# A three-layer attention kernel: its first six slots written out call by call

## The diff under test

Each engine's loop over slots becomes `begin()`, a regular `slot(k)` for k = 6 to 15, and `end()`. Calls on units are split into halves (keys by head, values and attention by tile pair, probabilities and statistics by half). In the regular slots and the end the calls stand as before. A wait of the transposes becomes finer: a half waits for its own half of the remainders before it. In `begin()` the order differs. On TensorE the first head of the second keys stands ahead of the first scores, the values of unit 0 ahead of its transposes, and the scores' weights between the transposes. On ScalarE the second stream's cast precedes the first keys' casts, and other casts stand later or between calls. On VectorE remainders, statistics and zeroings move likewise. Cut to the openings of three engines and the changed waits:

```diff
 # VectorE
-                if k == -1:
-                    copy_x0_lo(0)
-                    a_low(0)
...
-                if k in (-1, 0):
-                    copy_x0_lo(k + 2)
...
-                if k in (1, 2):
-                    zero_q_lo(k - 1)
...
+            def begin():
+                copy_x0_lo(0)
+                a_low(0)
+                copy_x0_lo(1)
+                copy_y_lo(0, 0, 1)
+                copy_y_lo(0, 1, 2)
+                zero_q_lo(0)
+                maxima(0)
+                shift(0)
+                copy_y_lo(1, 0, 1)
+                copy_y_lo(1, 1, 2)
+                sum_exps(0)
+                copy_x0_lo(2)
+                invert_sums(0)
+                vr_weights_low(0)
+                maxima(1)
+                vr_weights_low(1)
+                shift(1)
+                copy_y_lo(2, 1, 2)
+                sum_exps(1)
+                invert_sums(1)
+                zero_q_lo(1)
+                copy_pt_lo(0, 0, 1)
+                copy_v_lo(0)
+                copy_pt_lo(0, 1, 2)
+                maxima(2)
+                shift(2)
+                a_low(1)
+                statistics(0, 0)
+                sum_exps(2)
+                statistics(0, 1)
+                copy_pt_lo(1, 0, 1)
+                copy_y_lo(3, 1, 2)
+                invert_sums(2)
...
 # ScalarE
-                if k == -1:
-                    copy_x_hi(1)
...
+                copy_x_hi(0)
+                a_high(0)
+                spread(0)
+                copy_x_hi(1)
+                copy_y_hi(0, 0)
+                copy_y_hi(0, 1)
+                spread(1)
+                copy_y_hi(1, 0)
+                copy_y_hi(1, 1)
+                exp(0)
+                copy_x_hi(2)
+                vr_weights_high(0)
+                copy_x_hi(3)
+                copy_qk(1)
+                vr_weights_high(1)
+                spread(2)
+                copy_y_hi(2, 0)
+                copy_y_hi(2, 1)
+                exp(1)
+                copy_x_hi(4)
+                copy_y0_lo(2)
+                copy_pt_hi(0, 0)
+                copy_v_hi(0)
+                copy_pt_hi(0, 1)
+                a_high(1)
+                spread(3)
+                copy_y_hi(3, 0)
+                copy_x_hi(5)
+                relu(0, 0)
+                relu(0, 1)
+                exp(2)
+                copy_pt_hi(1, 0)
+                copy_y_hi(3, 1)
...
 # TensorE
-                if k == 0:
-                    pe.wait_ge(a_hi_done, 1)
+                if k == 1:
+                    pe.wait_ge(y_hi_copied, h + 1)
+                    pe.wait_ge(y_lo_copied, h + 1)
...
-                        pe.wait_ge(pt_lo_copied, 2 * k)
+                    pe.wait_ge(pt_lo_copied, 2 * (k - 1) + (2 if at_once(k - 1) else half + 1))
...
+                warm_up(3)
+                first_scores_weights()
+                warm_up(2)
+                first_keys()
+                warm_up(3)
+                project_keys(1, 0)
+                scores(0)
+                project_keys(1, 1)
+                affine_weights(1)
+                scores(1)
+                project_keys(2, 0)
+                project_keys(2, 1)
+                project_values(0, 0)
+                project_values(0, 1)
+                subtract_y_high(2, 0)
+                transpose_probs(0, 0)
+                scores_weights(1)
+                transpose_probs(0, 1)
+                scores(2)
...
```

More of the change, by code:

```diff
@@ L217, in tiles @@
             return STREAM_TILES[stream(k)]
-        def over_slots(slot):
-            for k in range(-1, UNITS + 2):
-                slot(k)
         def pe_subtracts(k):
@@ L390, in own_inverses, with normalise @@
                                    ALU.mult).then_inc(rsum_own_done, 1)
-            def normalise(k):
+            def normalise(k, half):
                 nt = tiles(k)
[L395 to L402, removed]
+                own = slice(half * nt, (half + 1) * nt)
+                pool.wait_ge(rsum_own_done, k + 1)
+                if exists(k - 1):
+                    pool.wait_ge(pt_ready[half], k)
+                pool.tensor_tensor(probs[:, half * TILES:half * TILES + nt, :, :],
+                                   expd[:, k % 2, own, :].rearrange("p a (s f) -> p a s f", s=1).to_broadcast([P, nt, SPT, F]),
+                                   rsum_own[:, k % 2, own, :].rearrange("p a (s f) -> p a s f", f=1).to_broadcast([P, nt, SPT, F]),
+                                   ALU.mult).then_inc(probs_done[half], 1)
             def inverse_deviation(k):
@@ L428, in weigh @@
                                    ALU.mult).then_inc(weighed_done, 1)
-            def slot(k):
-                one = k - 1
-                if k == -1:
[L433 to L447, removed]
@@ L449, in _ @@
-            over_slots(slot)
+            def begin():
+                affine_matrices()
+                own_inverses(0)
+                normalise(0, 0)
+                normalise(0, 1)
+                copy_x0_lo(3)
+                copy_x0_lo(4)
+                own_inverses(1)
+                normalise(1, 0)
+                normalise(1, 1)
+                copy_x0_lo(5)
+                own_inverses(2)
+                normalise(2, 0)
+                normalise(2, 1)
+                read_out_weights()
+                inverse_deviation(0)
+                apply_norm(0)
+                own_inverses(3)
+                normalise(3, 0)
+                normalise(3, 1)
+                inverse_deviation(1)
+                apply_norm(1)
+                own_inverses(4)
+                normalise(4, 0)
+                normalise(4, 1)
+                inverse_deviation(2)
+                apply_norm(2)
@@ new lines, in slot, with end @@
+            def slot(k):
+                own_inverses(k - 1)
+                normalise(k - 1, 0)
+                normalise(k - 1, 1)
+                if last_layer(k - 3):
+                    weigh(k - 3)
+                inverse_deviation(k - 3)
+                if not last_layer(k - 3):
+                    apply_norm(k - 3)
+            def end():
+                own_inverses(15)
+                normalise(15, 0)
+                normalise(15, 1)
+                weigh(13)
+                inverse_deviation(13)
+                own_inverses(16)
+                normalise(16, 0)
+                normalise(16, 1)
+                weigh(14)
+                inverse_deviation(14)
+                own_inverses(17)
+                normalise(17, 0)
+                normalise(17, 1)
+                weigh(15)
+                inverse_deviation(15)
+                weigh(16)
+                inverse_deviation(16)
+                inverse_deviation(17)
@@ L451, in _ @@
+            begin()
+            for k in range(FIRST_REGULAR, FIRST_OF_END):
+                slot(k)
+            end()
         @block.scalar
@@ L568, in sum_weighed @@
                 ins.then_inc(dots_done, 1)
-            def slot(k):
-                now, after, one, two = k, k + 1, k - 1, k - 2
-                if k == -1:
[L573 to L590, removed]
-                    copy_x_hi(1)
[L592 to L596, removed]
-                if k == 0:
[L598 to L629, removed]
@@ L631, in _, with begin @@
-            over_slots(slot)
+            def begin():
+                copy_x_hi(0)
[31 more added lines that the diff above has]
+                copy_y_hi(3, 1)
+                copy_y0_lo(3)
+                copy_v_hi(1)
+                copy_pt_hi(1, 1)
+                copy_qk(2)
+                vr_weights_high(2)
+                spread(4)
+                copy_y_hi(4, 0)
+                relu(1, 0)
+                copy_y_hi(4, 1)
+                add_eps(0)
+                negate_means(0)
+                relu(1, 1)
+                exp(3)
+                copy_y0_lo(4)
+                copy_pt_hi(2, 0)
+                copy_pt_hi(2, 1)
+                copy_v_hi(2)
+                spread(5)
+                copy_y_hi(5, 0)
+                a_high(2)
+                add_eps(1)
+                negate_means(1)
+                exp(4)
+                copy_y_hi(5, 1)
+                relu(2, 0)
+                relu(2, 1)
+                copy_y0_lo(5)
+                copy_x_hi(6)
+                copy_pt_hi(3, 0)
+                copy_pt_hi(3, 1)
+                copy_v_hi(3)
+                spread(6)
+                copy_y_hi(6, 0)
+                copy_y_hi(6, 1)
+                add_eps(2)
+                negate_means(2)
+                exp(5)
+                relu(3, 0)
+                relu(3, 1)
+                copy_x_hi(7)
+                copy_pt_hi(4, 0)
+                copy_pt_hi(4, 1)
@@ new lines, in slot, with end @@
+            def slot(k):
+                copy_v_hi(k - 2)
+                spread(k + 1)
+                copy_y_hi(k + 1, 0)
+                copy_y_hi(k + 1, 1)
+                add_eps(k - 3)
+                if not last_layer(k - 3):
```

(332 more changed lines are left out.)

139 lines of the change are left out of this document (12 added, 127 removed).

## What the kernel has to compute

```python
q, k, v = heads(Wq), heads(Wk), heads(Wv)
att = softmax(einsum('bhfd,bhgd->bhfg', q, k) / sqrt(no))
o = einsum('bhfg,bhgd->bhfd', att, v)
o = relu(o + einsum('bfi,oi->bfo', x, Wr))
x = (o - mu) * rsqrt(var + eps) * lnw + lnb        # three times
y = sigmoid(x.reshape(B, -1) @ Wf.T + bf)
```

## The kernel as it stood

| | before |
|---|---|
| median of three runs | 114.67 us (114.20 to 114.84) |
| the profiled execution | 114.64 us |
| span of its slowest core | 112.9 us |
| VectorE (DVE) busy | 104.9 us, 93% |
| TensorE matmuls (PE) busy | 99.6 us, 88% |
| ScalarE (ACT) busy | 93.4 us, 83% |
| GpSimd (POOL) busy | 85.4 us, 76% |

### Its profile

One profiled execution on the slowest core, in us unless ns is written; L12 is line 12 of the kernel. 1 busy time (PEld: TensorE's weight loads), 2 busy tenths in 40 slices (PEclk: granted clock), 3 DMA queues, 4 the chain that ended last, 5 costly groups with the idle time before them and its releaser, 6 DMA issues. The chain is left out here.

```text
span 112.9 us, 3983 instructions; the slowest of 8 cores (111.8 to 112.9 us)
## 1 busy us (share of the span) xinstructions
PE 99.6 (88%) x1412; PEld 79.9 (71%) x1412; DVE 104.9 (93%) x356; ACT 93.4 (83%) x255; POOL 85.4 (76%) x145
## 2 busy tenths in 40 slices
PE   5699799999998999999999999999999997789500
PEld 1236576886978697879798989888797976678400
DVE  5557989999999999999999999999999999989992
ACT  5267998999799998989898898999898987658830
POOL 6650399499999989798687999797999576498390
PEclk9999999999999999999999999999999999999955
DMA  3898000000000000000000000000000000000000
GB/s 86 88 222 292 16 0 6 3 9 0 0 3 6 0 0 6 0 0 6 0 9 3 0 6 0 6 0 0 0 6 0 6 3 3 6 0 0 0 3 0
DMA packets 1408, 2.23 MB, mean 20 GB/s; under 512 B 309, under 2 KB 1005, under 8 KB 1389
## 3 DMA queue, kind: packets, MB, share of 16 engines
q1 hardware_dynamic: 1309, 1.90, 7.5%
q10 hardware_dynamic: 80, 0.09, 0.3%
HBM read 1.99 MB, written 0.00 MB: 18 GB/s over the span
## 5 line engine op out<-in xcount | busy, mean ns | idle before, releaser
L399 POOL TENSOR_TENSOR probs<-expd,rsum_own 120x480 f32<-120x480 f32 (+1 forms) x36 | 32.6, 925 | 1.4
L410 POOL TENSOR_TENSOR rstd<-var_eps,minus_half 120x4 f32<-120x4 f32 (+1 forms) x18 | 17.2, 957 | 7.5 <-ACT var_eps L555 7.4
L985 PE MATMUL s_ps<-y_hi,q_hi 128*128 128x80 f16 x198 | 21.0, 203 | 0.9 <-issue 0.7
L507 ACT ACTIVATE y_hi<-y_ps 128x480 f16<-128x480 f32 (+1 forms) x36 | 18.5, 541 | 3.7 <-PE y_ps L932 2.5
L985 PE MATMUL s_ps<-y_lo,q_hi 128*128 128x80 f16 x198 | 21.0, 203 | 0.0
L416 POOL TENSOR_SCALAR normed<-o_sb,neg_mean,rstd 120x128 f32<-120x128 f32 x44 | 19.3, 453 | 2.1 <-POOL rstd L410 2.1
L725 DVE TENSOR_TENSOR pt_lo<-pt_ps,pt_hi 120x480 f16<-120x480 f32 (+3 forms) x25 | 19.6, 806 | 0.6 <-ACT pt_hi L533 0.5
L985 PEld LDWEIGHTS s_ps<-y_hi,q_hi 128*128 128x128 f16 x198 | 18.2, 100 | 2.6 <-ACT y_hi L507 2.0
L682 DVE TENSOR_TENSOR y_lo<-y_ps,y_hi 128x480 f16<-128x480 f32 (+1 forms) x32 | 18.2, 604 | 1.4 <-ACT y_hi L507 1.4
L985 PEld LDWEIGHTS s_ps<-y_lo,q_hi 128*128 128x128 f16 x198 | 18.2, 100 | 0.3
L533 ACT ACTIVATE pt_hi<-pt_ps 120x480 f16<-120x480 f32 (+1 forms) x36 | 17.6, 554 | 0.0
(11 more groups left out here) (128 smaller groups left out, 304.1 us busy)
## 6 DMA issues: line engine op xcount, KB each, us to landing
w_in<-in_w SPq DMA_DIRECT2D x2, 256.0 KB, 5.9
x_t<-in_x SPq DMA_DIRECT2D x1, 420.0 KB, 6.8
x_t<-in_x SPq DMA_DIRECT2D x2, 120.0 KB, 4.3
x_t<-in_x SPq DMA_DIRECT2D x1, 240.0 KB, 5.5
read_out_in<-in_read_out SPq DMA_DIRECT2D x1, 180.5 KB, 7.1
w_qk_in<-in_w_qk SPq DMA_DIRECT2D x1, 128.0 KB, 2.4
w_vr_in<-in_w_vr SPq DMA_DIRECT2D x1, 128.0 KB, 4.9
x_t<-in_x ACTq DMA_DIRECT2D x1, 90.0 KB, 3.7
```

Source lines behind the costliest of these rows:

```text
L399: pool.tensor_tensor(probs[:, half * TILES:half * TILES + nt, :, :], expd[:, k % 2, own, :].rearrange("p a (s f) -> p a s f", s=1).to_broa ...
L410: pool.tensor_tensor(rstd[:, k % NORM_BUFS, 0:nt], var_eps[:, k % 2, 0:nt], minus_half[:, 0:nt], ALU.pow).then_inc(rstd_done, 1)
L507: act.activation(y_hi[:, h, 0:cols], y_ps[:, h * 512:h * 512 + cols], ACT.Copy).then_inc(y_hi_copied, 1)
L985: ins = pe.matmul(s_ps[:, t * H * F:(t + 1) * H * F], xs, y, start=(s == 0 and m == 0), stop=(s == SPT - 1 and m == len(parts) - 1))
```

## Expected

VectorE was taken to bound the kernel from the first scores on. Idle time of 0.64 + 0.59 + 0.1 = 1.33 us replaces 2.02 us, gaining 0.7 us: 114.0 us, range 113.0 to 114.9 us.

## Measured

New time over old: 0.9935, so faster.

| | before | after |
|---|---|---|
| median of six runs | 114.62 us | 113.88 us |
| ratio to before | 1 | 0.9935 (0.9913 to 0.9957) |
| the profiled execution | 114.64 us | 113.70 us |
| span of its slowest core | 112.9 us | 112.0 us |
| VectorE busy | 104.9 us | 104.8 us |

The account below looks back on a forecast made before the run.

Parts of the forecast that it names:

- That VectorE bounds the kernel from the opening on, and that what it gains there stays: From the first scores on VectorE sets the time; busy throughout 60 to 70 us, its opening lateness remains at the end.
- That two moves into waits carry the gain, and the rest is order: A 0.65 us remainder fills the keys' wait, a 0.69 us zeroing the scores' wait; 0.7 us gained, the rest only order.
- That the wait for the first cast of probabilities would nearly go: VectorE's third early wait, 0.30 us before; of it and of new waits behind it 0.1 us was left.
- That only listed waits count: Three early VectorE waits, 2.02 us in all, become 1.33 us of idle time, and 0.7 us are gained.
- The wait ahead of the first keys' remainder: VectorE's 1.29 us wait falls to 0.64 us; ScalarE's earlier second-stream cast takes 0.59 us, hardly holding up the keys.
- The wait for the first scores: VectorE's 0.43 us wait, plus 0.65 us, plus 0.2 us for the second keys' head, minus 0.69 us zeroing, becomes 0.59 us.
- The way in which it could have been slower, new waits in slots 2 to 5: VectorE waits 0.43 us on ScalarE and GpSimd in each of four slots, 1.7 us: 115.7 us; slower by over 0.5%: 0.14.

## Looking back

### Why the prediction was right, and where it was not

The forecast was 114.0 us by a gain of 0.7 us; measured were 113.88 us and 0.74 us. That the two agree so well is partly luck. The sum took listed waits alone, and had them fall by 0.7 us. From VectorE's first remainder to the maxima of unit 6 (called the opening here; medians over the eight cores) they fell by 0.59 us. Short holds, which the sum did not know, gave 0.30 us more, and behind the opening 0.26 us were given back.

- **That VectorE bounds the kernel from the opening on, and that what it gains there stays.** Right. Its busy time is unchanged (104.9 and 104.8 us), it has no listed wait from 38 to 95 us on any core in either kernel, and of 1.15 us that the maxima of unit 6 start earlier, 0.89 us are left at its last instruction.
- **That two moves into waits carry the gain, and the rest is order.** This is the step that failed. With only these two moves (the second stream's remainder in the wait for the first keys, a zeroing in the wait for the first scores) the kernel was no faster in two runs: ratios 1.0027 (0.9992 to 1.0061) and 1.0018 (0.9978 to 1.0057). The time came back as a wait for the first cast of probabilities, 0.98 us on seven of eight cores in place of some 0.30 us. With the new order, the first scores in front of the second keys, and neither move the ratio was 0.9959 (0.9932 to 0.9985): the order, which the prediction put at nothing, gives about half of the gain, and without it the moves give nothing.
- **That the wait for the first cast of probabilities would nearly go.** It did, but the prediction gave no reason for it beside the two moves. It takes the order: a second zeroing of 0.69 us now stands in front of that cast, and ScalarE makes one cast of inputs ahead of it and no longer two (the rows are below). That one cast of inputs a slot later, on top of the two moves, cut the wait from 0.98 to 0.58 us, but in time no gain is shown (0.9988, 0.9955 to 1.0021).
- **That only listed waits count.** Not in the sum: short holds, in which VectorE waits for its own last result or, too briefly to be listed, for another engine. They cost 1.57 us in the opening before and 1.27 us after, and in the run with order alone they are 0.41 of the 0.44 us that the opening gained.
- **The wait ahead of the first keys' remainder, forecast at 0.64 us.** 0.67 to 0.69 us on five cores: the keys are hardly held up, as forecast. On the other three it is 1.14 to 1.52 us, because ScalarE's cast of the second stream now stands ahead of the keys and waits for that stream's data. Not foreseen; the rows below have one of them.
- **The wait for the first scores, forecast at 0.59 us on account of the second keys in front.** 0.15 to 0.16 us on five cores and 0.76 to 1.05 us on three, whose TensorE was still at half its later pace. With the first scores in front again the kernel took 113.78 us, ratio 0.9916 (0.9886 to 0.9946), not told apart from the change's 0.9935 (0.9913 to 0.9957): on cores at half pace the head in front delays the scores (the wait was 0.29 to 0.54 us without it), and on undisturbed cores it shortens the opening by 0.11 to 0.28 us.
- **The way in which it could have been slower, new waits in slots 2 to 5.** It did not come; from 17 us to unit 6 VectorE has no listed wait in either kernel.

ScalarE ahead of the first cast of probabilities, before (first two rows) and after (the other two), each on the slowest core:

```profile
14.93 0.98 ACT L466 ACTIVATE x<-x_t 128x480 f16<-128x480 f32 x2
16.26 0.82 ACT L533 ACTIVATE pt_hi<-pt_ps 120x360 f16<-120x360 f32 x2
...
14.72 0.59 ACT L486 ACTIVATE x<-x_t 128x480 f16<-128x480 f32 x1
15.67 0.46 ACT L553 ACTIVATE pt_hi<-pt_ps 120x360 f16<-120x360 f32 x1
```

ScalarE after the change, on a core whose second stream arrives late:

```profile
4.71 0.50 ACT L503 ACTIVATE q_hi<-x 128x360 f16<-128x360 f16 x1 [0.20 <-DVE x L751]
5.95 0.60 ACT L486 ACTIVATE x<-x_t 64x480 f16<-64x480 f32 x1 [0.73 <-DMA x_t<-in_x]
6.46 0.80 ACT L527 ACTIVATE y_hi<-y_ps 128x360 f16<-128x360 f32 x2
```

**The main cause.** VectorE's opening shrank by 0.97 us, from 34.45 to 33.48 us, of which waits are 0.59 us and short holds 0.30 us, and it took both parts. The new order of the calls takes away short holds and the wait for the first probabilities; only with that are the two moves into earlier waits worth anything (0.63 us of opening in the new order, 0.04 us in the old).

The medians hide how large the effect is, since on some cores inputs come late or TensorE runs the first scores at half pace. On the cores with neither (their wait ahead of the first keys within 0.05 us of the shortest) the parts stand apart:

| kernel | opening of such cores, us |
|---|---|
| before | 34.29 (two cores) |
| the two moves alone | 34.27 to 34.44 (five) |
| the two moves, one cast of inputs later | 33.92 to 33.94 (three) |
| the new order alone, first scores in front | 33.73 to 33.74 (two) |
| order and moves, first scores in front | 33.05 to 33.09 (three) |
| after | 32.81 to 32.94 (two) |

So up to 1.48 us are gained on an undisturbed core, and the time, which is that of the slowest core, gains 0.74 us. The runs do not separate the calls within the order, such as the casts, the split remainders and the finer wait of the transposes.

**What was given back.** From the maxima of unit 6 to VectorE's end 0.26 us of the lead are lost. No wait is listed up to 95 us, but in slot 6 the keys' remainder and in slot 8 the probabilities' remainder run late by some 0.08 and 0.14 us. The likely reason is read from ScalarE: VectorE moved ahead by more than ScalarE did. Before, in slot 6, ScalarE started the keys' cast ahead of VectorE's maxima (first fence: ScalarE before; second: VectorE before); after the change it starts behind them (third: ScalarE; fourth: VectorE). This is read from the traces of the slowest core of each kernel and was not tried by itself, so the cause stays open.

```profile
39.00 1.18 ACT L507 ACTIVATE y_hi<-y_ps 128x480 f16<-128x480 f32 x2
```

```profile
39.41 0.40 DVE L690 TENSOR_REDUCE smax<-s_ps 120x6 f32<-120x240 f32 x1
...
40.30 1.21 DVE L682 TENSOR_TENSOR y_lo<-y_ps,y_hi 128x480 f16<-128x480 f32 x2
```

```profile
38.56 1.18 ACT L527 ACTIVATE y_hi<-y_ps 128x480 f16<-128x480 f32 x2
```

```profile
38.24 0.40 DVE L782 TENSOR_REDUCE smax<-s_ps 120x6 f32<-120x240 f32 x1
...
39.16 1.26 DVE L774 TENSOR_TENSOR y_lo<-y_ps,y_hi 128x480 f16<-128x480 f32 x2
```

### What to carry to other kernels

Here work moved into an early wait of the bounding engine was gained only when the next thing that this engine waits for came earlier as well: follow the move to the next wait, and ask what that one hangs on. Where the timeline shows few waits, compare starts with the recorded ends of the instructions before: independent work between an instruction and the one that needs its result was worth about 0.12 us each time here. And compare cores of like condition: here the median over all of them showed 0.97 us where undisturbed cores gained up to 1.48 us.

### What the runs showed of the hardware

- **A VectorE instruction that needs the result of the one right before it starts later than one that does not.** Independent neighbours start some 0.08 us ahead of the recorded end of the last one, and a shift behind its own maxima 0.03 us after it, so each such pair costs about 0.12 us. The Trainium skill, "VectorE: DVE Perf Modes", section "The DRAIN you can't avoid", says that a next instruction that is not held starts earlier; the independent neighbours of this trace agree, by 0.08 us.
- **TensorE's pace in the first scores differs from core to core.** On one core after the change the products of the first scores start 0.06 to 0.07 us apart until 8.8 us and then 0.036 us; on another they start 0.036 us apart from the first one at 7.6 us. As an estimate, 80 columns at 1.2 and 2.4 GHz take 0.067 and 0.033 us, so these are the clock's two levels. The view of the window from 7 to 9 us shows a granted clock of 1.00 on both, but the first clock record in the trace stands at 8.85 us on the first core and at 6.27 us on the second, both at full clock; ahead of it the view counts 1.00 for want of a record. Both cores had run the same warm-up products. On the three cores that were still at the slower pace the wait for the first scores is 0.76 to 1.05 us, on the other five 0.15 to 0.16 us. The Trainium skill, "TensorE: Matmul & The Clock Gate", Part 1, says that the moment of the change varies from run to run; here it varies between the cores of one run.

TensorE on the first of these two cores (first fence) and on the second:

```profile
8.59 0.27 PE L1157 MATMUL s_ps<-y_lo,q_hi 128*128 128x80 f16 x1
8.66 0.27 PE L1157 MATMUL s_ps<-y_hi,q_hi 128*128 128x80 f16 x1
...
8.96 0.20 PE L1157 MATMUL s_ps<-y_hi,q_hi 128*128 128x80 f16 x1
9.00 0.20 PE L1157 MATMUL s_ps<-y_lo,q_hi 128*128 128x80 f16 x1
```

```profile
7.62 0.20 PE L1157 MATMUL s_ps<-y_hi,q_hi 128*128 128x80 f16 x1
7.66 0.20 PE L1157 MATMUL s_ps<-y_lo,q_hi 128*128 128x80 f16 x1
```
